# A two-layer normalised convolution on TensorE: matmul tiles of 512 columns in place of 256

## The diff under test

A round (`f`) now has two of the former ones: its products have 512 columns, so an image-layer takes 4 rounds and half as many matmuls. The y products fill four PSUM banks (`ps_y`) and the x products the other four (`ps_x`). The relu reads 2048 elements a partition as soon as y is filled, and the add as many once x is filled. The next y products wait for the relu, the next x products for the add. Group sums and biases go into `ps_x` after the third tap of a round's y products. The result tile has one buffer in place of three, and the order of ScalarE's and VectorE's small work follows the new rounds.

```diff
-ROUNDS = SLOTS
+EACH = 2
+ROUNDS = SLOTS // EACH
...
+HOOK_AFTER = 2
+def round_of(y, p, f):
+    before = ROUNDS * (2 * p - (p > 0)) if y == 0 else ROUNDS * (2 * p + 2 - (p == IMAGES - 1))
+    return before + f
...
-        T2 = [sb(f"result{i}", [P, QUADS, H]) for i in range(T2_SLOTS)]
+        T2 = sb("result", [P, QUADS, EACH, H])
-        R = [sb(f"relu{i}", [P, QUADS, H]) for i in range(R_SLOTS)]
+        R = [sb(f"relu{i}", [P, QUADS, EACH, H]) for i in range(R_SLOTS)]
...
-        ps = [ctx.enter_context(nc.psum_tensor(f"ps{i}", [P, QUADS, BANK], fp32)) for i in range(SETS)]
+        ps_y = ctx.enter_context(nc.psum_tensor("ps_y", [P, QUADS, BANK], fp32))
+        ps_x = ctx.enter_context(nc.psum_tensor("ps_x", [P, QUADS, BANK], fp32))
...
-            def conv1(p, e):
-                take("conv", 1, p, e)
-                if e == 0:
+            def conv1(p, f):
+                n = round_of(1, p, f)
+                t1 = T1[p % 2]
+                pe.wait_ge(relued, n)
+                if f == 0:
...
                 for t in range(NTAP):
                     side, i = t // TAPS, t % TAPS
                     for r in range(QUADS):
                         for q in range(QUADS):
-                            nc.tensor.matmul(to[Q * r:Q * (r + 1), q, 0:H],
-                                             w1[p % 2][Q * q:Q * (q + 1), t * Q:(t + 1) * Q],
-                                             t1[Q * q:Q * (q + 1), r, e + side, i:i + H],
-                                             start=(t == 0), stop=False, skip_group_check=True)
+                            k = EACH * f + side
+                            done = nc.tensor.matmul(ps_y[Q * r:Q * (r + 1), q, :],
+                                                    w1[p % 2][Q * q:Q * (q + 1), t * Q:(t + 1) * Q],
+                                                    t1[Q * q:Q * (q + 1), r, k:k + EACH, i:i + H],
+                                                    start=(t == 0), stop=(t == NTAP - 1))
+                    if t == HOOK_AFTER:
+                        last_mini = -1
+                        if f == 0:
+                            pe.wait_ge(added, n)
+                            bias_product(1, p)
+                            last_mini = MINI["bias", 1, p]
+                        if f == ODDS_SUM and p + 1 < IMAGES:
+                            pe.wait_ge(added, n)
+                            group_sums(1, p + 1)
+                            last_mini = MINI["sum", 1, p + 1]
...
+                done.then_inc(y_filled, 1)
+                pe.wait_ge(added, n)
+                if last_mini >= 0:
+                    pe.wait_ge(mini_read, last_mini + 1)
                 for side in range(SIDES):
                     for r in range(QUADS):
                         for q in range(QUADS):
-                            done = nc.tensor.matmul(to[Q * r:Q * (r + 1), q, H:2 * H],
-                                                    perm[Q * q:Q * (q + 1), side, :],
-                                                    t1[Q * q:Q * (q + 1), r, e + side, 1:1 + H],
-                                                    start=False, stop=(side == 1), skip_group_check=True)
-                done.then_inc(filled, 1)
+                            k = EACH * f + side
+                            done = nc.tensor.matmul(ps_x[Q * r:Q * (r + 1), q, :], perm[Q * q:Q * (q + 1), side, :],
+                                                    t1[Q * q:Q * (q + 1), r, k:k + EACH, 1:1 + H],
+                                                    start=(side == 0), stop=(side == SIDES - 1))
+                done.then_inc(x_filled, 1)
...
+            def relu(y, p, f):
+                n = round_of(y, p, f)
+                if f == 0:
+                    act.wait_ge(mini_read, MINI["bias", y, p] + 1)
+                act.wait_ge(y_filled, n + 1)
+                to, got = R[n % R_SLOTS][:].rearrange("p q k h -> p q (k h)"), ps_y[:]
...
+            def add(y, p, f):
+                n = round_of(y, p, f)
+                dve.wait_ge(relued, n + 1)
+                dve.wait_ge(x_filled, n + 1)
+                if y and ROUNDS * p + f:
+                    dve.wait_ge(turned_out, EACH * (ROUNDS * p + f))
+                to = T2[:] if y else T1[p % 2][:, :, EACH * f:EACH * (f + 1), 1:1 + H]
+                nc.vector.tensor_tensor(to, ps_x[:].rearrange("p q (k h) -> p q k h", h=H), R[n % R_SLOTS][:],
+                                        ALU.add).then_inc(added, 1)
```

More of the change, by code:

```diff
@@ L21 @@
 BANK = 512
-SETS = 2
-T2_SLOTS = 3
 R_SLOTS = 2
@@ L26 @@
 NTAP = SIDES * TAPS
+FOLDS = SLOTS - 1
 PRM = Q * (1 + SIDES + TAPS) + 1
@@ L31, with slots_freed, small_products, squares_at @@
 IN_DMAS, OUT_DMAS, HALO0_DMAS, HALO1_DMAS = QUADS, QUADS, 2, 3
[L32 to L49, removed]
+ODDS_SUM, ODDS_PAD = 1, 2
+EVENS_SUM = 2
+EVENS_IN_A = {2: (1,), 3: (2, 3)}
+EVENS_IN_B = {0: (4,), 1: (5, 6, 7), 2: (8,)}
+HOOK_AFTER = 2
+def slots_freed(f):
+    if f == 0:
+        return (1,)
+    return (2 * f, 2 * f + 1) if f < ROUNDS - 1 else (2 * f, 2 * f + 1, SLOTS)
+def round_of(y, p, f):
+    before = ROUNDS * (2 * p - (p > 0)) if y == 0 else ROUNDS * (2 * p + 2 - (p == IMAGES - 1))
+    return before + f
+def small_products():
+    order = [("sum", 0, 0)]
     for p in range(IMAGES + 1):
         if p < IMAGES:
[L52 to L68, removed]
+            order.append(("bias", 0, p))
+        if p:
+            order.append(("bias", 1, p - 1))
+        if p < IMAGES:
+            order.append(("sum", 1, p))
+        if p + 1 < IMAGES:
+            order.append(("sum", 0, p + 1))
+    return {key: n for n, key in enumerate(order)}
+MINI = small_products()
 def norms_before(y, p):
     return 2 * p + y
+def squares_at(kind, p):
+    if kind == "odds":
+        return SLOTS * (2 * p + 2) + (sum(map(len, EVENS_IN_A.values())) if p + 1 < IMAGES else 0)
+    return SLOTS * (2 * p + 1)
 def build(nc, x, params, consts, out):
@@ L93, in build @@
         T1 = [sb(f"odds{i}", [P, QUADS, SLOTS + 1, HP]) for i in range(2)]
-        T2 = [sb(f"result{i}", [P, QUADS, H]) for i in range(T2_SLOTS)]
+        T2 = sb("result", [P, QUADS, EACH, H])
         pixels = sb("pixels", [P, HB, RUN])
-        R = [sb(f"relu{i}", [P, QUADS, H]) for i in range(R_SLOTS)]
+        R = [sb(f"relu{i}", [P, QUADS, EACH, H]) for i in range(R_SLOTS)]
         fold = sb("fold", [P, QUADS, H])
-        junk = [sb(f"junk{y}", [P, QUADS, H]) for y in range(2)]
+        junk = sb("junk", [P, QUADS, H])
         par = [sb(f"parameters{y}", [P, PRM]) for y in range(2)]
@@ L141, in build @@
         padded1 = sem("padded1")
-        biased = sem("biased")
-        filled = sem("filled")
+        y_filled = sem("y_filled")
+        x_filled = sem("x_filled")
+        mini_filled = sem("mini_filled")
+        mini_read = sem("mini_read")
         inverted = sem("inverted")
-        moments_read = sem("moments_read")
-        evac0 = sem("evac0")
-        evac1 = sem("evac1")
+        added = sem("added")
+        squared = sem("squared")
         relued = sem("relued")
@@ L212, in _ @@
         def _(pe):
[L213 to L223, removed]
             def group_sums(y, p):
-                take("sum", y, p)
+                n = MINI["sum", y, p]
@@ L235, in bias_of @@
-            def bias_of(weights, center_y, to, column, first):
-                for q in range(QUADS):
[L237 to L251, removed]
@@ L253, in conv0, with bias_product @@
-            def conv0(p, e):
-                take("conv", 0, p, e)
-                if e == 0:
+                done.then_inc(mini_filled, 1)
+            def bias_product(y, p):
+                n = MINI["bias", y, p]
+                pe.wait_ge(scaled1 if y else scaled0, p + 1)
+                pe.wait_ge(mini_read, n)
+                weights = w1[p % 2] if y else w0
+                for q in range(QUADS):
+                    done = nc.tensor.matmul(ps_x[Q * q:Q * (q + 1), 0, 0:1],
+                                            weights[0:Q, NTAP * Q:(NTAP + 1) * Q], center[y][0:Q, :],
+                                            start=True, stop=True)
+                done.then_inc(mini_filled, 1)
@@ L256, in conv0 @@
+            def conv0(p, f):
+                n = round_of(0, p, f)
+                if n:
+                    pe.wait_ge(relued, n)
+                if f == 0:
                     pe.wait_ge(scaled0, p + 1)
@@ L263, in conv0 @@
                         for r in range(QUADS):
[L264 to L267, removed]
-                                             start=(t == 0), stop=False, skip_group_check=True)
[L269 to L272, removed]
+                            k = SLOTS * q + EACH * f + side
@@ new lines, in conv0 @@
+                            rows, part = slice(Q * r, Q * (r + 1)), slice(Q * q, Q * (q + 1))
+                            if f or q or r:
+                                done = nc.tensor.matmul(ps_y[part, r, :], w0[rows, t * Q:(t + 1) * Q],
```

(191 more changed lines are left out.)

85 lines of the change are left out of this document (23 added, 62 removed).

## What the kernel has to compute

```python
def conv(inputs, u, v, w, b):
    kern = jnp.einsum('lj,lk,li->ijkl', u, w, v)
    out = lax.conv_general_dilated(inputs, kern, window_strides=(1, 1), padding='SAME',
                                   dimension_numbers=('NHWC', 'HWIO', 'NHWC'))
    return relu(out + b)

def gn(v, G=8, eps=1e-5):
    B, H, W, C = v.shape
    g = v.reshape(B, H, W, G, C // G)
    m, s = g.mean((1, 2, 4), keepdims=True), g.var((1, 2, 4), keepdims=True)
    return ((g - m) / sqrt(s + eps)).reshape(v.shape)

x = x + conv(gn(x), *layer0)
x = x + conv(gn(x), *layer1)
```

## The kernel as it stood

| | |
|---|---|
| time, median of 3 runs (lowest, highest) | 9471.57 us (9460.57, 9487.57) |
| profiled execution: time, span | 9445.61 us, 9443.8 us |
| mean granted clock of TensorE | 0.875 |
| PE busy (matmul) | 6294.2 us, 67% |
| PEld busy (weight load) | 4385.9 us, 46% |
| DVE, ACT, POOL busy | 29%, 25%, 10% |
| chain that ended last | PE 66%, issue 28%, DVE 2%, ACT 2% |
| DMA queue of instructions (q8) | 2090 packets, 34.24 MB |

### Profiler output for the unedited kernel

One profiled execution on the slowest core, in us unless ns is written; L12 is line 12 of the kernel. 1 busy time (PEld: TensorE's weight loads), 2 busy tenths in 40 slices (PEclk: granted clock), 3 DMA queues, 4 the chain that ended last, 5 costly groups with the idle time before them and its releaser, 6 DMA issues.

```text
span 9443.8 us, 546978 instructions
## 1 busy us (share of the span) xinstructions
PE 6294.2 (67%) x267392; PEld 4385.9 (46%) x267392; DVE 2737.5 (29%) x3596; ACT 2399.8 (25%) x3970; POOL 967.3 (10%) x453
## 2 busy tenths in 40 slices
PE   5666666666666666666666666666666666666666
PEld 3444444444444444444444444444444444444444
DVE  2232222322222222232232222222223222232232
ACT  2222222222222222222222222222222222222221
POOL 1011011010110101101011011010100101101010
PEclk8888888888888888888888888888888888888898
DMA  3223322232222322233222332233322332223212
GB/s 81 62 60 74 68 60 62 61 80 62 60 62 61 80 62 60 62 65 75 62 60 63 70 70 62 60 71 67 64 62 60 73 69 60 62 63 78 62 43 59
DMA packets 187957, 614.14 MB, mean 65 GB/s; under 512 B 13360, under 2 KB 54704, under 8 KB 185776
## 3 DMA queue, kind: packets, MB, share of 16 engines
q1 hardware_dynamic: 116144, 310.70, 15.4%
q10 hardware_dynamic: 69632, 268.45, 13.6%
HBM read 268.72 MB, written 268.44 MB: 57 GB/s over the span
## 4 chain that ended last, share of the span: by engine, by line
PE 66%; issue 28%; DVE 2%; ACT 2%; DMA 0%; POOL 0%; SPq 0%; DVEq 0%; POOLq 0%; ACTq 0%
PE ps L295 25%; PE ps L265 25%; PE ps L276 8%; PE ps L302 8%; DVE result L469 2%; ACT relu L348 2%; PE ps L231 0%; DMA raw<-in_x 0%; POOL fold L208 0%; PE ps L237 0%; DVE evens L459 0%; ACT junk L335 0%; DVE sums L492 0%; PE ps L270 0%; DVE small L505 0%
## 5 line engine op out<-in xcount | busy, mean ns | idle before, releaser
L265 PE MATMUL ps<-evens,scaled 32*32 32x256 f32 x98304 | 2616.4, 429 | 1324.5 <-issue 1174.0
L295 PE MATMUL ps<-odds,scaled 32*32 32x256 f32 x98304 | 2612.8, 428 | 1155.9 <-issue 938.8
L265 PEld LDWEIGHTS ps<-evens,scaled 32*32 32x32 f32 x98304 | 1639.3, 109 | 2051.8 <-issue 1563.0
L295 PEld LDWEIGHTS ps<-odds,scaled 32*32 32x32 f32 x98304 | 1650.3, 109 | 1887.7 <-issue 1327.3
L469 DVE TENSOR_TENSOR odds<-ps,relu 128x1024 f32<-128x1024 f32 x512 | 627.4, 1225 | 3440.8 <-ACT relu L345 3440.8
L469 DVE TENSOR_TENSOR result<-ps,relu 128x1024 f32<-128x1024 f32 x512 | 627.0, 1225 | 3118.5 <-ACT relu L348 3118.5
L345 ACT ACTIVATE relu<-ps,bias 128x1024 f32<-128x1024 f32 x512 | 570.2, 1114 | 3502.5 <-PE ps L276 3493.9
L348 ACT ACTIVATE relu<-ps,bias 128x1024 f32<-128x1024 f32 x512 | 570.0, 1113 | 2887.5 <-PE ps L302 2859.2
L302 PE MATMUL ps<-odds,constants 32*32 32x256 f32 x32768 | 1060.8, 413 | 262.0 <-issue 261.1
L276 PE MATMUL ps<-evens,constants 32*32 32x256 f32 x32768 | 1085.0, 413 | 201.4 <-issue 201.1
L208 POOL TENSOR_TENSOR fold<-fold,evens 128x1024 f32<-128x1024 f32 x384 | 838.7, 2184 | 2010.3 <-DVE evens L459 2000.4
(11 more groups left out here) (39 smaller groups left out, 788.1 us busy)
## 6 DMA issues: line engine op xcount, KB each, us to landing
raw<-in_x SPq DMA_DIRECT2D x256, 1024.0 KB, 15.1
out<-pixels ACTq DMA_DIRECT2D x256, 1024.0 KB, 13.2
odds<-odds SPq DMA_DIRECT2D x64, 384.0 KB, 3.8
evens<-evens SPq DMA_DIRECT2D x64, 96.0 KB, 2.1
odds<-odds SPq DMA_DIRECT2D x64, 96.0 KB, 3.3
evens<-evens SPq DMA_DIRECT2D x64, 32.0 KB, 2.7
odds<-odds SPq DMA_DIRECT2D x64, 32.0 KB, 3.6
parameters<-in_params SPq DMA_DIRECT2D x2, 96.5 KB, 2.0
```

What stands on the lines that cost most here:

```text
L265: nc.tensor.matmul(to[Q * q:Q * (q + 1), r, 0:H], w0[Q * r:Q * (r + 1), at * Q:(at + 1) * Q], N0[Q * r:Q * (r + 1), SLOTS * q + e + side, ...
L295: nc.tensor.matmul(to[Q * r:Q * (r + 1), q, 0:H], w1[p % 2][Q * q:Q * (q + 1), t * Q:(t + 1) * Q], t1[Q * q:Q * (q + 1), r, e + side, i:i ...
```

## On the chip

Faster: a run takes 34.5% less time than it did.

| | before | after |
|---|---|---|
| time, median (lowest, highest) | 9475.22 us (9460.57, 9487.57), 4 runs | 6206.8 us (6195.59, 6208.09), 4 runs |
| profiled execution: time, span | 9445.61 us, 9443.8 us | 6208.09 us, 6206.2 us |
| mean granted clock of TensorE | 0.875 | 0.917 |
| instruction queue (q8) | 2090 packets, 34.24 MB | 1074 packets, 17.60 MB |

The ratio is 0.6548, with a 95% interval of 0.6536 to 0.6561. The time lies 1.1 ms under the lower end of the forecast range, and under the 7.03 ms that the prediction took for pure array time.

A forecast was written before the change was run, and what follows sets the result against it. The prediction took TensorE, with its instruction supply, to bound the kernel. 512 rounds at 14.35 us make 7.35 ms, plus about 0.5 ms of remaining waits, sum 7.85 ms: 7850 us, range 7300 to 8600.

The forecast's parts named there:

- pure array time: TensorE's products over the whole kernel: 7.03 ms, claimed to stay the same after the change.
- Instruction supply limits TensorE: TensorE bounds the kernel with its instruction supply; the change halves the instructions and doubles the columns of each.
- The undisturbed 7.49 us: Spacing of relus of clean rounds before: 6.9 us of array time plus about 39 ns an instruction; 1024 rounds make 7.67 ms.
- A round has 16 tiles busy for 429 ns an instruction: Products of a round before: 256 instructions on 16 tiles side by side, 256 x 429 / 16 = 6.9 us of array time.
- 858 + 39 ns: Time per instruction after, on each tile: a round takes 16 x (858 + 39) ns = 14.35 us, 512 rounds 7.35 ms.
- 39 ns are paid per instruction: Cost beside the array time of TensorE's products, kept per instruction, so halved in total with half the instructions.
- A third of the 1.77 ms outside of steady rounds stays: Issue waits, taken for late instruction loading, and waits for the add: about 0.5 ms stays as instruction chunks last twice as long.
- The waits for a whole PSUM set go: TensorE's waits for the add, 216 us the largest, go because small products move into the x banks amid the y taps.
- Relu and add are hidden: Relu, about 2.2 us, fits under the x products; add, about 2.4 us, under the next y products (10.8 us).
- 2.4 ms would come on top: Strongest opposing case: y and x lose double buffering, relu and add exposed every round, 10.2 ms; chance of slower 0.04.
- the 3.6 us of x products: Length of the x products meant to cover the relu: 4 x 897 ns = 3.6 us.

## Afterwards

### Why the change made it faster, and where the prediction went wrong

The main cause is the instruction feed. Before, TensorE started 128 matmuls over 2.40 us and then none for 1.32 us, block after block of 256 instructions (16 KB): the packet with the next block started to move 1.23 us after a block had begun, took 1.08 us, and its first matmul started 1.40 us after it had landed. With 37.5% of the columns left out and every instruction kept, the blocks still came every 3.71 us and that kernel still took 9365 us against 9461 us, so its pace did not depend on the columns. With 512 columns a block lasts 4.3 us, longer than the 3.71 us it takes to come, and the pause is gone. An undisturbed round went from 7.22 us for 256 columns (the median) to 8.65 us for 512.

An image took 146.5 us before and 95.9 us after. By parts, each worked out from rounds and from runs without the large transfers:

| us an image | before | after | saved |
|---|---|---|---|
| rounds at the undisturbed pace | 16 x 7.22 = 115.5 | 8 x 8.65 = 69.2 | 46.3 |
| large transfers | 146.5 - 123.6 = 22.9 | 95.9 - 78.1 = 17.8 | 5.1 |
| rest: PSUM sets, group sums, biases, ScalarE's chain | 8.1 | 8.9 | -0.8 |

64 times 50.6 us is 3.24 ms of the 3.27 ms that were saved. The first row can be split by the starts of matmuls. Of two former rounds, 14.44 us, the four blocks' starts took 4 x 2.40 = 9.6 us and the pauses the other 4.84 us. The new round's starts take 8.13 us, and 0.52 us pass before the next y products, which wait for the relu. Per image that is 38.7 us less of pauses, 11.8 us less because products of twice the columns start less than twice as far apart, and 4.2 us more for the relu.

The prediction, point by point:

- *Instruction supply limits TensorE, and twice the columns per instruction relieves it.* Right in direction, but it saw this only in the long issue waits. The undisturbed 7.49 us were taken for array work and a cost per instruction, and most of the gain lay there: 46.3 us of 50.6 us an image.
- *A round has 16 tiles busy for 429 ns an instruction, so 7.03 ms of array time stay.* This is the step that failed. 429 ns is the length of a matmul's record, whose end is modelled, and not the time for which a tile is taken. Within a block the kernel before began a matmul every 18.9 ns, 16 x 18.9 = 302 ns a tile, already much less than 429. The kernel after needs 8.65 us / 16 = 541 ns a tile and instruction, with the wait for the relu, where 858 + 39 ns were forecast. That is 512 x (14.35 - 8.65) us = 2.92 ms too much. The Trainium skill ("Perfetto Trace Analysis", Summary: the profiler window per engine type) says that the reported end of a TensorE instruction is an estimate; these rows agree.
- *39 ns are paid per instruction.* What lay beside the products was the pauses, and it was more: 2 x 1.32 us a round. They vanish from undisturbed rounds with 512 columns. With the columns of the new kernel cut to 320 on average, they are back in 36 of the 64 undisturbed rounds that were looked at.
- *A third of the 1.77 ms outside of steady rounds stays, 0.5 ms.* Far too little, in the other direction. The large transfers alone still cost 1.12 ms (6207 us, and 5084 us with almost no load and store), against 1.47 ms before; the rest of the small work costs 8.9 us x 64 = 0.57 ms. Twice the time per block did not hide blocks that are late behind 4 MB of queued transfers: rounds there still take 14 to 16 us. Spreading the same transfers over the rounds brought 531 us, so the queued amount matters; why the other 592 us of their cost stay is open. TensorE also loses its clock in such a pause: 0.50 granted in the 4 us after one of 7 us.
- *The waits for a whole PSUM set go.* They went (the largest from 216 us to 0.3 us), but TensorE now waits for VectorE's reduction in the middle of the y products (rounds of 11.0 and 13.4 us without any transfer), so this term brought nothing: -0.8 us an image.
- *Relu and add are hidden; were they exposed in every round, 2.4 ms would come on top.* The add (2.29 us) is hidden. The relu is not wholly: the 3.6 us of x products that were to cover it came from the same record lengths, and x products start over only 2.0 to 2.1 us, while the relu ends 0.62 + 1.97 = 2.59 us after the start of the last y product. So about half a microsecond is exposed in most rounds, some 0.28 ms in all, which the prediction put at nothing. The list of waits shows only 49 us of it, because it counts from the modelled ends of records.

The two errors were of opposite sign: 2.92 ms too much for the rounds, and about 1.2 ms too little for the rest.

### What to carry to other kernels

With thousands of small matmuls, look first for pauses at regular counts of instructions: 128 matmuls and their weight loads filled one 16 KB packet here, and packets came one in 3.71 us on average. As long as a block's work was shorter than that, wider instructions paid, and fewer columns paid almost nothing (1.0% of the time for 37.5% of the columns). Take a tile's occupancy, and what TensorE waits for, from the starts of matmuls and never from the length of their records: both the 7.03 ms of array time and the 49 us of waits for the relu went wrong there. Look for late instructions behind large queued transfers; here spreading the same bytes over the rounds gave back 531 us.

### What the runs showed of the hardware

- Blocks of 256 TensorE instructions came 3.71 us apart on average where no large transfer held them up, with 160 columns a product (1321 blocks) as with 256 (1079 blocks). A packet of 16 KB moved in 1.1 us; the rest of the 3.71 us was the 1.2 us from the start of a block to the start of the next packet, and the 1.4 us from its landing to the first matmul. What fills these two no run here shows.
- Dense matmuls on 32 x 32 tiles began every 18.9 ns at 256 columns (2.40 us for 128) and every 31.9 ns at 512 (8.13 us for 256): twice the columns cost 69% more.
- Pauses behind 4 MB of transfers before taps lasted up to 8.1 us in the kernel before and 5.5 us in the kernel after, and the granted clock after them was 0.50 to 0.64.
